# Causal mask of the narrow query tiles: from TensorE products to VectorE's maximum

## The diff under test

The six narrow slots of a group get the form that the 16 wide ones have: the mask is added by VectorE within the operation that takes the maximum, one operation per head, and TensorE no longer adds it as a product of the identity with the mask.

```diff
                         q, heads, step = SLOTS[k]
-                        if len(heads) == 1:
-                            keys = (q + 1) * P
-                            dve.tensor_tensor_reduce(masked_row[:, n % 2, 0:keys], columns(slot, q, 1, step)[:, 0, :],
-                                                     mask_wide[:, SEQ - keys:SEQ], 1.0, LOWEST, ALU.add, ALU.max,
-                                                     mx[:, g % 2, heads[0]:heads[0] + 1, q]).then_inc(s_read, 1)
-                        else:
-                            dve.tensor_reduce(mx[:, g % 2, heads[0]:heads[-1] + 1, q],
-                                              columns(slot, q, len(heads), step), AX_X, ALU.max).then_inc(s_read, 1)
+                        keys = (q + 1) * P
+                        for h, j in enumerate(heads):
+                            ins = dve.tensor_tensor_reduce(
+                                masked_row[:, n % 2, h * step:h * step + keys], columns(slot, q, len(heads), step)[:, h, :],
+                                mask_wide[:, SEQ - keys:SEQ], 1.0, LOWEST, ALU.add, ALU.max, mx[:, g % 2, j:j + 1, q])
+                        ins.then_inc(s_read, 1)
...
-                            to, diagonal = h * step, b == (q + 1) * P and len(heads) > 1
+                            to = h * step
                             mm = pe.matmul(flat[:, to + a:to + b], QT[0:STACK, g % KEPT, j, q * P:(q + 1) * P],
-                                           KT[0:STACK, g % KEPT, a:b], start=True, stop=not diagonal)
-                            if diagonal:
-                                mm = pe.matmul(flat[:, to + b - P:to + b], ident_b[:, :], mask_s[:, :],
-                                               start=False, stop=True)
+                                           KT[0:STACK, g % KEPT, a:b], start=True, stop=True)
```

## The computation

```python
scores = jnp.einsum('bqhd,bkhd->bhqk', xq, xk) / math.sqrt(HEAD_DIM)
causal = jnp.tril(jnp.ones((s, s), dtype=bool))
scores = jnp.where(causal[None, None], scores, -jnp.inf)
probs = jax.nn.softmax(scores.astype(jnp.float32), axis=-1).astype(xq.dtype)
out = jnp.einsum('bhqk,bkhd->bqhd', probs, xv).reshape(b, s, N_HEADS * HEAD_DIM)
```

## The kernel as it stood

| | |
|---|---|
| time, median of 3 runs | 965.3 us (965.14 to 965.75) |
| the profiled execution's own time | 964.25 us |
| its span on the slowest core (core 0) | 962.7 us |
| spans of the 8 cores | 958.9 to 962.7 us |
| busy over the whole span | TensorE 912.6 us, VectorE 572.3, ScalarE 508.9, GpSimd 452.7 |
| busy in 180 to 220 us | TensorE 38.76 us, VectorE 31.60, ScalarE 29.56, GpSimd 5.57 |
| busy in 220 to 260 us | TensorE 38.87 us, VectorE 32.23, ScalarE 28.71, GpSimd 8.01 |
| busy in 260 to 300 us | TensorE 38.88 us, VectorE 32.52, ScalarE 29.00, GpSimd 11.07 |
| busy in 300 to 340 us | TensorE 36.11 us, VectorE 6.38, ScalarE 28.26, GpSimd 16.82 |
| granted TensorE clock | 1.00 in all these windows |

### Profiler output for the unedited kernel

One profiled execution on the slowest core, in us unless ns is written; L12 is line 12 of the kernel. 1 busy time (PEld: TensorE's weight loads), 2 busy tenths in 40 slices (PEclk: granted clock), 3 DMA queues, 4 the chain that ended last, 5 costly groups with the idle time before them and its releaser, 6 DMA issues.

```text
span 962.7 us, 17186 instructions; the slowest of 8 cores (958.9 to 962.7 us)
## 1 busy us (share of the span) xinstructions
PE 912.6 (95%) x6672; PEld 730.2 (76%) x6672; DVE 572.3 (59%) x1072; ACT 508.9 (53%) x888; POOL 452.7 (47%) x405
## 2 busy tenths in 40 slices
PE   3999999999999899989999999989989999999998
PEld 2887433443433487989998989989989999999996
DVE  4569878788784156756466663564553454454534
ACT  4430676777777744844555445445535545545432
POOL 5420151112132453566757766475465576576530
PEclk9999999999999999999999999999999999999999
DMA  7146222033410000222334223413313323322100
GB/s 213 37 117 136 89 44 48 20 64 85 87 29 2 12 1 1 88 67 94 104 110 132 67 88 110 128 38 111 120 45 109 111 61 94 110 74 82 51 28 23
DMA packets 41383, 72.87 MB, mean 76 GB/s; under 512 B 5686, under 2 KB 10998, under 8 KB 41303
## 3 DMA queue, kind: packets, MB, share of 16 engines
q1 hardware_dynamic: 41303, 71.78, 26.0%
HBM read 67.11 MB, written 4.46 MB: 74 GB/s over the span
## 4 chain that ended last, share of the span: by engine, by line
PE 50%; DVE 7%; POOL 4%; ACT 2%; issue 2%; DVEq 0%; ACTq 0%; POOLq 0%
PE bank L1992 16%; PE bank L1969 14%; PE bank L1982 4%; PE bank L2048 3%; PE bank L2088 3%; PE bank L1381 2%; DVE l_qg_hi L1125 2%; PE bank L2078 1%; POOL l_qg_lo L1116 1%; PE bank L2075 1%; PE bank L2064 1%; POOL l_prior_keys_values L1583 1%; DVE l_qg_lo L1127 1%; DVE l_y_lo L1873 1%; PE bank L2290 1%
## 5 line engine op out<-in xcount | busy, mean ns | idle before, releaser
L789 ACT ACTIVATE att_exp<-bank 128x512 f32<-128x512 f32 x288 | 160.9, 599 | 55.1 <-PE bank L901 53.1
L835 DVE CUSTOM_DVE_ANT_0 att_masked_row<-bank,att_mask_wide 128x640 bf16<-128x640 f32 (+3 forms) x128 | 126.3, 1021 | 25.4 <-PE bank L877 24.4
L765 POOL TENSOR_SCALAR_AFFINE_SELECT att_exp<-att_exp 128x512 f32<-128x512 f32 x64 | 39.5, 634 | 195.9 <-ACT att_exp L789 195.8
L1992 PE MATMUL bank<-l_kv_first_hi,l_rows 128*128 128x256 f32 x672 | 108.7, 284 | 0.0
L901 PE MATMUL bank<-att_QT,att_KT 99*128 99x512 bf16 (+3 forms) x384 | 102.6, 329 | 5.4 <-ACT att_exp L789 2.7
L1839 DVE TENSOR_TENSOR l_prior_keys_values<-l_prior_keys_values,l_k_scales 128x256 f32<-128x256 f32 x82 | 75.0, 953 | 45.4 <-ACT l_prior_keys_values L1688 43.6
L877 PE MATMUL bank<-att_KT,att_QT 96*128 96x512 bf16 (+3 forms) x384 | 95.6, 327 | 3.7 <-DVE att_max L839 1.1
L1992 PEld LDWEIGHTS bank<-l_kv_first_hi,l_rows 128*128 128x128 f32 x672 | 91.9, 188 | 1.6
L901 PEld LDWEIGHTS bank<-att_QT,att_KT 99*128 99x128 bf16 x384 | 31.8, 97 | 76.4 <-ACT att_exp L789 54.5
L1992 PE MATMUL bank<-l_kv_second_hi,l_rows 128*128 128x256 f32 x480 | 77.6, 283 | 6.9 <-ACT l_kept_products L1665 4.2
L1969 PE MATMUL bank<-l_own,l_qg_hi 128*128 128x256 f32 x512 | 75.2, 283 | 4.1 <-POOL l_qg_lo L1116 2.7
(11 more groups left out here) (280 smaller groups left out, 2088.8 us busy)
## 6 DMA issues: line engine op xcount, KB each, us to landing
l_qg_raw<-in_L_weights SPq DMA_DIRECT2D x64, 256.0 KB, 3.9
l_kv_first_raw<-in_L_weights SPq DMA_DIRECT2D x32, 256.0 KB, 3.6
l_decays<-in_decays SPq DMA_DIRECT2D x16, 512.0 KB, 6.2
l_out_raw<-in_L_weights SPq DMA_DIRECT2D x32, 256.0 KB, 2.9
l_kv_second_raw<-in_L_weights SPq DMA_DIRECT2D x32, 256.0 KB, 3.9
query_parts<-att_exp SPq DMA_DIRECT2D x24, 128.0 KB, 2.4
att_QT<-query_parts SPq DMA_DIRECT2D x7, 384.0 KB, 5.9
att_exp<-in_L_attn_qkv SPq DMA_DIRECT2D x7, 256.0 KB, 8.3
```

Source lines behind the costliest of these rows:

```text
L765: nc.gpsimd.affine_select(e, e, [[0, REP], [1, P]], ALU.is_ge, zero, base=0, channel_multiplier=-1).then_inc(causal, 1)
L789: nc.scalar.activation(E[:, U % RING, j, :], score_bank(i), ACT.Exp, scale=SCALE).then_inc(e_ready, 1)
L835: dve.tensor_tensor_reduce(masked_row[:, n % 2, 0:keys], columns(slot, q, 1, step)[:, 0, :], mask_wide[:, SEQ - keys:SEQ], 1.0, LOWEST, AL ...
L1992: mm = pe.matmul(to, x[:, i, rows, P * c:P * (c + 1)], weight[:, HALF * c:HALF * (c + 1)], start=(start and k == 0), stop=(stop and k == 3 ...
```

## On the chip

Run time stayed within half a per cent, up by 0.28%.

The changed kernel takes 968.3 us (median), against 965.3 us: the ratio is 1.0028, with a 95% interval of 1.0017 to 1.0039. It is slower by about 3 us. Times here are medians of all executions, while ratios, and averages over executions, leave out those in which the cores of one die ran at a lower clock, so a ratio can differ a little from that of two medians.

A forecast was written before the change was run, and what follows sets the result against it. TensorE was taken to bound attention, with VectorE setting one point of every group. A 1.9 us saving over seven groups, less perhaps 0.4 us in group 0, gave 965.3 - 1.5 = 963.8 us, between 960.5 and 966.8.

The forecast's parts named there:

- what the kernel is nearly always short of: Until about 300 us, in attention: TensorE, busy 38 to 39 us of every 40, against about 32 for VectorE.
- What TensorE saves ahead of the turn: Mask products of slots 0 and 1, 0.48 us a group: their saving only lengthens TensorE's 0.31 us wait for VectorE.
- Slot 0 was to take 0.85 us on VectorE: Ahead of the turn: four fused operations of 128 columns take about 0.85 us, where slot 0 takes 0.64 us before.
- Slots 0 and 1 grew: On VectorE, slots 0 and 1 together were to grow by 0.4 us.
- The turn was to move 0.2 us later in a group: The turn moves 0.2 us later; TensorE's work up to slot 2 about covers the 0.4 us growth of slots 0 and 1.
- The products of slots 2 to 5 were to be saved in full: On TensorE, eight mask products a group save 0.48 us; net about 0.27 us in each of seven groups, 1.9 us.
- Group 0 was to cost perhaps 0.4 us: In group 0 the maxima run ahead and fillers pad TensorE; VectorE's longer slots cost perhaps 0.4 us.
- The strongest way to end slower: Short fused operations don't overlap, each costing 0.15 us over its columns; slots 0 and 1 grow over 1 us: 968 us.

## Looking back

### Why the prediction was wrong

Main cause: TensorE loses its full clock. Once in each group TensorE turns the row maxima by a transposition (the turn below), and it stands there, doing nothing, until VectorE has read slot 0. The change makes these stands longer: 1.41 us at the second turn where it was 0.93, and 0.89 us at the later ones where it was 0.31; at the first turn 0.67 us ahead of the transposition where there was nearly none, and 1.12 us behind it where it was 0.88. Behind one to three of these stands on every core the granted clock falls from 1.00 to 0.50 (2.4 to 1.2 GHz) for 3.4 us or twice that. Each 3.4 us adds 1.2 to 1.65 us; from the first turn to the last that makes 207.9 us on average, against 204.5 us for the whole change at full clock and 204.9 us before. With fillers (products that nobody uses) at the first turn and the mask products of slots 0 and 1 put back on TensorE, all of the change's VectorE work kept, the clock stayed full on all cores in that stretch, and the ratio to the kernel before was 1.0005 (0.9994 to 1.0015) and not 1.0028 (1.0017 to 1.0039). Averaged over all cores and executions, the change had lengthened the span from 961.2 to 964.2 us, and what the mean granted clock lacks of full, taken as time, from 2.0 to 5.1 us; this kernel has 962.1 and 2.4 us.

The Trainium skill, page "TensorE: Matmul & The Clock Gate", Part 1 on the clock gate, says that the default state is throttled and that activity releases the throttle, and it names the two levels 1.2 and 2.4 GHz. The trace agrees on the levels: only 1.00 and 0.50 appear in windows that lie wholly on one of them. That the lower one is the default, no run here shows.

Point by point:

- TensorE was taken as what the kernel is nearly always short of: true only in part. That was read from a busy share of 38 to 39 us in 40. With the 16 mask products of a group removed and VectorE left as before, the period from turn to turn fell from 29.52 to 29.29 us, not by their 0.96 us. The rest is lost at two places: at the turn TensorE waits for VectorE, and in slots 4 and 5 it waits for ScalarE's exponentials.
- What TensorE saves ahead of the turn was to lengthen the wait there and bring nothing: right in direction. With VectorE as before, the stand grew from 0.31 to 0.65 us. That this wait has a price of its own was the step left out: the prediction took it as lost time and nothing more, and it named no way for the clock to change.
- Slot 0 was to take 0.85 us on VectorE: right, 0.84 us. Slots 0 and 1 grew from 1.74 us (start of the first reduction to the copy of the turned maxima) to 2.22 us, 0.48 and not 0.4.
- The turn was to move 0.2 us later in a group, with the rest covered by TensorE's work up to slot 2: right. With the mask products put back on TensorE and VectorE's longer slots kept, the period was 29.77 us against 29.52.
- The products of slots 2 to 5 were to be saved in full, 0.48 us: wrong, 0.23 us. With slots 0 and 1 left as before and only slots 2 to 5 changed, the period was 29.29 us. It was 29.29 us too with all mask products removed and VectorE's plain reductions kept, so VectorE's longer slots 2 to 5 are not what takes the rest. In slots 4 and 5 the score products wait for ScalarE to free a bank, and start 0.65 us behind its exponential with the mask products or without. This is the mis-sized term of the sum: -0.23 + 0.24 is zero a period, where -0.27 in seven groups, 1.9 us, was forecast.
- Group 0 was to cost perhaps 0.4 us: too little. The first turn is 1.1 us later on average (95.7 to 96.8 us). Cores of one kernel differ by 2.6 us there, but it lies at 96.0 to 97.1 us on average in all four kernels whose slots 0 and 1 have the fused operations, and at 95.3 to 95.8 us in the three that have the plain reductions: about 1 us.
- The strongest way to end slower gave nearly the measured time, 968 us, by luck. Its reason was that short fused operations don't overlap; they do, and start 0.21 us apart.

So two steps failed. The saving in slots 2 to 5 was put 0.25 us a group too high, 1.8 us in seven groups, and that alone, with group 0, leaves the change at full clock no faster than before: 0.35 us less between the first and the last turn, about 1 us more ahead of them. The clock was left out, and it made the kernel slower: 3.4 us on average between the first and the last turn.

### What to carry to other kernels

Where fillers or a nearly unbroken stream keep TensorE at its full clock, small products that it "could do without" may be part of what keeps it there: with eight of the 16 put back in each group, and fillers at the first turn, no core lost the clock at a turn. Before removing work from TensorE, find the waits behind it and ask whether they grow: a wait of TensorE (a stand) that grows by half a microsecond on a path that another engine sets is free by the sum, and may cost 1.5 us by the clock. Look at the granted clock by windows of a few microseconds and on every core; the 40 slices of the profile's page showed tenths of 9 throughout, before and after, and the busy share was 3.00 of 3.00 us in a half-clock window.

### What the runs showed of the hardware that I had not expected

- The length of a stand (a time in which TensorE does nothing) does not fix the outcome. Behind the same 1.41 us at the second turn, cores 1, 2, 4, 5, 6 and 7 of the changed kernel lost the clock in the profiled execution, and cores 0 and 3, which had just had 6.8 us at half clock at the first turn, kept it. At the fifth turn, behind 0.88 to 0.89 us, some cores lost it; at the third and fourth, behind equal stands, none did. A stand of 1.17 us at the second turn cost no core the clock with the mask products in place, and three of eight without them. Later in the program, behind a stand of 2.68 us that the change doesn't touch, six of the eight cores of the kernel before kept the clock, and all eight of the kernel with slots 2 to 5 alone changed lost it. So something else counts too, what TensorE did before the stand or the moment at which the stand falls; which, was not taken apart.
- Closing one gap seems to move the loss, though this compares one execution of each kernel: with fillers put in at the first turn, cores 6 and 7 were at half clock for 6.8 us instead of 3.4 at the second turn, and core 3, which had lost none there, lost 3.4 us.
- Nearly every lost cycle counts: 3.4 us at half clock cost 1.45 to 1.65 us at the second and fifth turn, against 1.7 us if all had counted. At the first turn it is 1.2 to 1.35 us in the change, but 1.6 us with all mask products put back, or with all removed and VectorE's plain maximum kept; why stays open.
